# Flags of the attention made in convolution two, repeated for the heads turn by turn, and a new order of steps in the fused attention stages

## The chip, the core and the metric

The kernel runs on one core of a Trainium2 chip. The metric is the device time of one execution in microseconds. Five engines work at once and wait for each other by semaphores: TensorE (PE; its weight loads are shown apart as PEld), VectorE (DVE), ScalarE (ACT), GpSimd (POOL) and SyncE (SP, which here only issues transfers). Sixteen DMA engines carry out what the queues of SP, ACT and POOL issue.

## What is computed

A network on a graph of 6250 nodes and 106250 edges (sorted by destination `dst`, self loops among them), 128 features a node. Four blocks follow each other, each on a layer norm and ReLU of the sum so far:

```python
h = relu(layernorm(x)); x = x + L0(h)     # two weighted graph convolutions
h = relu(layernorm(x)); x = x + L1(h)     # attention, 4 node types, 8 edge types
h = relu(layernorm(x)); x = x + L2(h)     # one unweighted graph convolution
h = relu(layernorm(x)); x = x + L3(h)     # attention with 8 heads, then 5 hops, then a feed-forward
# L1: scores = sum(Q[dst] * (K[src] @ W_edge[type])) / sqrt(d) * mu[type]
#     attn = softmax over the edges of one dst;  out = segment_sum(V[src] * attn, dst)
# L3: e = sum(fh[src] * ft[dst] * attn_p) / D * log(in_deg)[dst]
#     a = exp(e - max) * sigmoid(gh[src] + gt[dst]) / sum;  5 times: f = 0.85 * segment_sum(f[src] * a) + 0.15 * fe
```

## The kernel before

The edges stand in 832 tiles of 128. Four tiles are a group (208 of them), four groups a turn (52 turns of 16 tiles). `turns` (L97) runs 51 turns as a loop and the last one written out.

**Stages.** `program` (L1837) calls, in order: two weighted convolutions (`aggregate_phase` with "edge"), `project_phase` "attention", `attend_phase` with one head, convolution three (`aggregate_phase` with no scale), `project_phase` "diffusion", `attend_phase` with eight heads and a gate, four hops (`aggregate_phase` with "heads"), the last steps. A `node_phase` stands between them. Stages end with a barrier of all engines.

**`aggregate_phase` (L213 to L416).** For each group SP loads the sources' indices (L278) once the ring of four groups is free (`summed`), POOL gathers 4 x 128 rows from the table (L289), ACT scales them by the edge's weight (L316; not in convolution three), PE multiplies them by a one-hot matrix of the destinations (L355), DVE adds the four results into `acc` at the windows of their destinations (L398) and builds the one-hot of two groups further on (L84). Ahead of the first turn DVE builds the first two one-hots, clears `ready_mark` and releases `added`. Convolution three has `beside=True`: ACT's queue copies `rowflags` eight times, once for each head, into `headflags`, two transfers of 6656 rows (L294 to L301).

**`project_phase` (L1438 to L1714).** It makes the tables of queries and keys, block after block of nodes. For "attention" each step of DVE makes `masked` (L1668) for PE, copies the turned keys `kT` (L1682) and then PE's product `kproj` to `kv` (L1685); SP stores `kv` (L1555). Beside the first six steps DVE makes the flags (`make_flags`, in parts 0 to 5, L1609 to L1648): for each place of an edge whether its neighbours, the first and the last edge of its tile have the same destination, as `rowflags` (`kept` in `env.acc`, `open_` in `env.SC`), and the like for tiles, `tileflags`. SP loads `sides` and `ends` for them ahead of `mu` (L1539, L1540) and stores the flags after the last key (`store_flags`, L1492 to L1499).

**`attend_phase` (L421 to L883).** A softmax over sorted edges without a second pass: for each turn a chain of steps on DVE, tied by the semaphore `chain`, finds running maxima (`top`), then running sums (`total`) over tiles of edges, with PE and ACT between: PE turns and spreads values (L596, L614, L565, L570), ACT copies the scores (`score_row`, L649), makes `ex` by an exponential (L678) and copies the weights of the turn before (`W`, L632 to L636). At the same time DVE multiplies the gathered rows of group g by `want` (L738, the product), adds the gate's terms (L761), reduces them to scores (L764), adds the sums of group g - 9 into `acc` (L723), and, in the gated stage, scales the rows of group g - 8 by `W` (L702, `scale_rows`), which stands ahead of the product. A turn has four such places, k = 0 to 3. At k = 1 and k = 3 the values that come back from other tiles are masked (`back_mine`, L747 and L758) and reduced to `carried` (L774 and L781), which the next steps take. In the gated stage SP waits for `flags_repeated` before its first load.

The order of the work is that of the code on each engine; nothing reorders it.

## Time and profile before

| | us |
|---|---|
| median of 3 runs | 11146.47 (11145.87 to 11148.07) |
| the profiled execution | 11134.53 |
| its span | 11132.7 |
| PE, PEld busy | 5337.8 (48%), 4454.2 (40%) |
| DVE busy | 5590.9 (50%) |
| ACT busy | 2448.2 (22%) |
| POOL busy | 7412.1 (67%) |

Times in the rows are microseconds from the start of the span, unless marked ns. A line number in a row is that of the kernel before. DMA share is the mean busy share of the sixteen DMA engines; PEclk is TensorE's granted clock as a share of its full speed, 1.0 of 2.4 GHz. An engine's wait is told with what ended it. Busy time of an engine over the whole span says little here, as the stages differ: a stage has to be looked at by itself. The stages that the change touches begin and end at: convolution two 1522.0 to 2573.7, projection "attention" 2659.9 to 2929.6, attention one 2929.6 to 4035.8, convolution three 4105.5 to 5187.1, attention two 5416.6 to 6583.3.

### The profile page before, as it was taken

Reading aid. Unit: us, or ns where it says so; the run is one execution under the profiler, and the core shown is the slowest. Engines: PE = TensorE matmul, PEld = TensorE weight load, DVE = VectorE, ACT = ScalarE, POOL = GpSimd, SP = SyncE. Lnnn points to the kernel's source line nnn. Section 1 sums busy time; section 2 is a strip of 40 time slices with the busy share of each in tenths; the row PEclk is TensorE's granted clock in tenths of the full one; section 3 lists DMA queues with packets and bytes.
Section 4 is the critical chain, followed back from the end, with each engine's and each line's share of the span. In section 5 each row is a group of like instructions: output and inputs, shape, how many; then the busy total and the mean of one; then the engine's idle time right before and its main releaser. Section 6 shows DMA issues by size and latency. Waiting matters only on the chain. (4 is left out here: it accounts for less than half of the span.)

```text
span 11132.7 us, 148365 instructions
## 1 busy us (share of the span) xinstructions
PE 5337.8 (48%) x24419; PEld 4454.2 (40%) x24419; DVE 5590.9 (50%) x17054; ACT 2448.2 (22%) x6677; POOL 7412.1 (67%) x8009
## 2 busy tenths in 40 slices
PE   3344444445777743443577754443444344444444
PEld 1233333333566643332466643333333333333333
DVE  7533333334477753334588864444444444444444
ACT  2322222223577740001465630000000000000002
POOL 6577767771377747774377747776777677767772
PEclk9999975556877765555677765555555555555556
DMA  1122222222555553221466642222222222222221
GB/s 28 35 53 53 53 55 53 53 53 97 200 159 158 158 117 83 53 53 40 135 172 169 170 120 53 53 53 57 53 53 53 57 53 53 53 57 53 53 53 38
DMA packets 944105, 880.00 MB, mean 79 GB/s; under 512 B 445670, under 2 KB 788304, under 8 KB 937458
## 3 DMA queue, kind: packets, MB, share of 16 engines
q0 software_dynamic: 266240, 603.67, 20.5%
q1 hardware_dynamic: 664148, 252.56, 8.9%
q10 hardware_dynamic: 13344, 20.50, 0.9%
q14 instruction: 347, 2.84, 0.1%
q8 instruction: 26, 0.43, 0.0%
HBM read 778.91 MB, written 117.36 MB: 81 GB/s over the span
## 5 line engine op out<-in xcount | busy, mean ns | idle before, releaser
L355 PE MATMUL sums<-onehot,rows 128*128 128x128 f32 x11648 | 3016.7, 441 | 4379.7 <-DVE rows L370 2488.4
L355 PEld LDWEIGHTS sums<-onehot,rows 128*128 128x128 f32 x11648 | 2593.0, 328 | 4804.1 <-DVE rows L370 2676.9
L289 POOL DMA_INDIRECT rows<-Ftab,idx x3328 | 3144.6, 945 | 1057.9 <-issue 1003.5
L398 DVE TENSOR_TENSOR acc<-acc,sums 128x128 f32 (+1 forms) x6240 | 1787.4, 286 | 2485.1 <-PE sums L355 1837.4
L289 POOL DMA_INDIRECT rows<-Htab,idx x2496 | 2358.4, 945 | 908.8 <-issue 617.1
L370 DVE TENSOR_TENSOR rows<-rows,W 128x512 f32<-128x512 f32 x832 | 575.9, 692 | 1869.0 <-DMA rows<-Ftab,idx 1869.0
L552 POOL DMA_INDIRECT big<-Ktab,idx x832 | 791.6, 951 | 574.5 <-DMA idx<-kidx_groups 324.4
L552 POOL DMA_INDIRECT big<-FTtab,idx x832 | 814.2, 979 | 463.6 <-issue 398.6
L84 DVE TENSOR_TENSOR onehot<-iota_near,dloc 128x512 f32<-128x512 f32 x1560 | 1064.1, 683 | 0.5 <-issue 0.2
L316 ACT ACTIVATE rows<-rows,eweight 128x128 f32<-128x128 f32 x1664 | 531.2, 390 | 1565.5 <-DMA rows<-Htab,idx 1565.5
L1209 ACT COPY staged<-acc 128x512 f32 (+1 forms) x28 | 17.3, 617 | 3280.8 <-PEq L1247 3222.1
L588 PE MATMUL want<-win,spread 128*128 128x128 f32 (+1 forms) x3328 | 677.7, 365 | 120.8 <-ACT spread L675 95.2
L603 PE MATMUL sums<-onehot,big 128*128 128x128 f32 x3328 | 661.3, 364 | 113.9 <-ACT big L657 97.4
L603 PEld LDWEIGHTS sums<-onehot,big 128*128 128x128 f32 x3328 | 605.7, 272 | 156.9 <-issue 117.7
L588 PEld LDWEIGHTS want<-win,spread 128*128 128x128 f32 x3328 | 572.2, 255 | 171.4 <-issue 137.6
L664 ACT ACTIVATE onehot<-iota,dloc 128x128 f32<-128x128 f32 x1664 | 527.8, 390 | 21.0 <-PEq L560 21.0
L723 DVE TENSOR_TENSOR acc<-acc,sums 128x128 f32 x1664 | 457.0, 275 | 41.5 <-issue 5.6
L1209 POOL COPY staged<-acc 128x512 f32 (+1 forms) x98 | 59.7, 612 | 456.4 <-PEq L1247 185.1
L675 ACT COPY spread<-flip 128x512 f32<-128x512 f32 x416 | 240.8, 579 | 482.0 <-PE flip L614 424.1
L330 POOL TENSOR_SCALAR onehot<-iota,places 128x128 f32<-128x128 f32 x416 | 242.8, 605 | 112.3 <-PE sums L352 61.6
L738 DVE TENSOR_TENSOR big<-big,want 128x512 f32<-128x512 f32 x416 | 279.9, 673 | 74.2 <-DMA big<-Ktab,idx 24.5
L764 DVE TENSOR_REDUCE score<-big 128x4 f32<-128x512 f32 (+1 forms) x416 | 281.6, 677 | 64.0 <-ACT ex L678 58.6
(241 smaller groups left out, 4990.7 us busy)
## 6 DMA issues: line engine op xcount, KB each, us to landing
win<-Dtab SPq DMA_DIRECT2D x832, 68.0 KB
win<-Qtab SPq DMA_DIRECT2D x832, 64.0 KB
rows<-Ftab,idx POOLq DMA_INDIRECT x3328
Ktab<-kv SPq DMA_DIRECT2D x49, 1024.0 KB
rows<-Htab,idx POOLq DMA_INDIRECT x2496
idx<-in_src_groups SPq DMA_DIRECT2D x1664, 2.0 KB
headflags<-rowflags ACTq DMA_DIRECT2D x2, 10010.0 KB, 93.3
big<-Ktab,idx POOLq DMA_INDIRECT x832
```

The source lines that it names most:

```text
L84: return nc.vector.tensor_tensor(out, columns.unsqueeze(1).to_broadcast([P, GT, P]), env.dloc[:, bass.ds(first_tile, GT)].unsqueeze(2).to_ ...
L289: nc.gpsimd.indirect_dma_start(rows[:, k, u, :], None, table, bass.IndirectOffsetOnAxis(ap=idx[:, k, u:u + 1], axis=0)).then_inc(fetched[k ...
L316: ins = nc.scalar.activation(rows[:, k, u, :], rows[:, k, u, :], ACT.Copy, scale=env.eweight[:, bass.ds(t + u, 1)])
L355: ins = nc.tensor.matmul(sums[:, k % BANKS, u, :], lhsT=rows[:, k, u, :], rhs=onehot[:, k, u, :], start=True, stop=True)
L370: nc.vector.tensor_tensor(v, v, w, ALU.mult).then_inc(scaled, 1)
L398: nc.vector.tensor_tensor(a, a, sums[0:M, k % BANKS, u, :], ALU.add).then_inc(added, 1)
L552: nc.gpsimd.indirect_dma_start(rows[:, slot(third, k), u, :], None, table, bass.IndirectOffsetOnAxis(ap=idx[:, k, u:u + 1], axis=0)).then_ ...
L588: ins = nc.tensor.matmul(want[:, (k + 1) % 2, u, 0:width], lhsT=spread[:, (k + 1) % 2, u, :], rhs=win[:, (k + 1) % RING, u, :], start=True ...
L603: ins = nc.tensor.matmul(sums[:, k % 2, u, :], lhsT=rows[:, slot(third + 1, k), u, width:full], rhs=onehot[:, slot(third + 1, k), u, :], s ...
L664: ins = nc.scalar.activation(onehot[:, at, u, :], env.iota[:, :], ACT.Abs, bias=env.dloc[:, bass.ds(n * GT + u, 1)], scale=-1.0)
L723: V.tensor_tensor(env.acc[:, col], env.acc[:, col], sums[:, (k + 1) % 2, u, :], ALU.add).then_inc(added, 1)
L764: V.tensor_reduce(score[:, k * GT:(k + 1) * GT, :], head_rows.rearrange("p u (h d) -> p u h d", h=H), AX.X, ALU.add).then_inc(scored, 1)
```

## The change

**Flags.** `make_flags` moves from the projection to `aggregate_phase`, called there with `flags="make"` for convolution two. It is one piece of 19 DVE instructions, after `ready_mark` and ahead of the first add; `kept` now lies in `env.den`, since `env.acc` takes the sums. SP loads `sides` and `ends` ahead of the first indices, and stores the flags after the last ones. `steps` in `project_phase` loses its `aside`.

**Repeats.** Convolution three has `flags="repeat"`: for each turn ACT waits for `summed` and issues two transfers of 128 rows. SP's wait for `flags_repeated` in attention two goes.

**Attention stages.** The product stands ahead of the scaling. The mask and the reduction of `carried` become two instructions, one for each side, that also write the sum of their output (`accum_out`). The steps that used `carried` move one place ahead, and with them `drop`, `new_top` and `fall` at k = 1 and the reciprocal of `total` at k = 3. The chain has 19 links instead of 21.

```diff
@@ aggregate_phase
+        if flags == "repeat":
+            @block.scalar
+            def _(act):
+                def body(turn, last):
+                    hold(act, env, summed, turn * RING + RING)
+                    for kind in range(2):
+                        act.dma_start(
+                            env.headflags[kind, bass.ds(turn * TURN * HEADS, TURN * HEADS), :].rearrange(
+                                "(t h) w -> t h w", h=HEADS),
+                            env.rowflags[kind, bass.ds(turn * TURN, TURN), :].unsqueeze(1).to_broadcast(
+                                [TURN, HEADS, FLAGW])).then_inc(repeated, 16)
+                turns(act, TURNS, body)
+                act.wait_ge(repeated, TURNS * 32)
...
             def _(sp):
+                if flags == "make":
+                    sp.dma_start(sides[:, :, :], env.ins["dst_sides"]).then_inc(sides_loaded, 16)
+                    sp.dma_start(ends, env.ins["dst_ends"].unsqueeze(0)).then_inc(sides_loaded, 16)
...
                 turns(sp, TURNS, body)
+                if flags == "make":
+                    for kind, made, rows_, tiles in ((1, kept_made, kept, tile_kept), (0, open_made, open_, tile_open)):
+                        sp.wait_ge(made, 1)
+                        sp.dma_start(env.rowflags[kind].rearrange("(b p) w -> p b w", p=P),
+                                     rows_.rearrange("p (b w) -> p b w", b=RB)).then_inc(flags_stored, 16)
+                        sp.dma_start(env.tileflags[kind:kind + 1, :, :],
+                                     tiles.rearrange("p (j t) -> p j t", j=3)).then_inc(flags_stored, 16)
+                    sp.wait_ge(flags_stored, 64)
...
-        if beside:
-            @block.scalar
-            def _(act):
-                for kind in range(2):
-                    act.dma_start(env.headflags[kind].rearrange("(t h) w -> t h w", h=HEADS),
-                                  env.rowflags[kind, 0:NT, :].unsqueeze(1).to_broadcast([NT, HEADS, FLAGW])
-                                  ).then_inc(env.flags_repeated, 16)
-                act.wait_ge(env.flags_repeated, 32)
...
+            if flags == "make":
+                make_flags(dve)
@@ attend_phase
-            if gated:
-                sp.wait_ge(env.flags_repeated, 32)
...
-                    if gated and is_group(a):
-                        dve.wait_ge(weights_copied, T - 1)
-                        scale_rows(a, third, k)
                     if is_group(g):
...
                         V.tensor_tensor(head_rows, head_rows, want[:, k % 2, :, 0:F], ALU.mult).then_inc(multiplied, 1)
+                    if gated and is_group(a):
+                        dve.wait_ge(weights_copied, T - 1)
+                        scale_rows(a, third, k)
...
                     if here and k == 1:
                         dve.wait_ge(runs_spread, c * 2 + 1)
-                        linked(V.tensor_tensor(back_mine[:, :, :], back, own, ALU.mult))
+                        for side in range(2):
+                            ins = V.scalar_tensor_tensor(out=back_mine[:, side, :], in0=back[:, side, :], scalar=1.0,
+                                                         in1=of_tile[:, :], op0=ALU.mult, op1=ALU.mult,
+                                                         accum_out=carried[:, side:side + 1])
+                        linked(ins)
...
                     if here and k == 3:
                         after_link()
-                        linked(V.tensor_reduce(carried[:, :], back_mine[:, :, :], AX.X, ALU.add))
+                        linked(V.scalar_tensor_tensor(out=total[:, :], in0=sum_flags[:, P + 1:2 * P + 1],
+                                                      scalar=carried[:, 0:1], in1=total[:, :], op0=ALU.mult, op1=ALU.add))
...
-            LINKS = 21 + (1 if gated else 0) + (1 if floor is not None else 0) + (1 if tiny else 0)
+            LINKS = 19 + (1 if gated else 0) + (1 if floor is not None else 0) + (1 if tiny else 0)
@@ project_phase
-                sp.dma_start(sides[:, :, :], env.ins["dst_sides"]).then_inc(sides_loaded, 16)
-                sp.dma_start(ends, env.ins["dst_ends"].unsqueeze(0)).then_inc(sides_loaded, 16)
...
-            if att:
-                store_flags(sp)
...
-            steps(dve, step, (lambda n: make_flags(dve, n)) if att else None)
+            steps(dve, step)
@@ program
-        aggregate_phase(nc, env, env.Htab, "edge", None, False)
+        aggregate_phase(nc, env, env.Htab, "edge", None, False, "make")
...
-        aggregate_phase(nc, env, env.Htab, None, None, False, True)
+        aggregate_phase(nc, env, env.Htab, None, None, False, "repeat")
```

On SP, the end of convolution two before (ISA rows are waits and register work):

```order
L278 ISA
L278 DMA idx<-in_src_groups 128x4
L99 REGISTER_ALU
L99 COMPARE_AND_BRANCH
L278 DMA idx<-in_src_groups 128x4 x4
```

and the same place now, the last turn of indices and what follows it:

```order
L309 DMA idx<-in_src_groups 128x4
L99 REGISTER_ALU
L99 COMPARE_AND_BRANCH
L309 DMA idx<-in_src_groups 128x4 x4
L315 DMA rowflags<-big 128x7x385
L317 DMA tileflags<-W 1x2688
L315 DMA rowflags<-big 128x7x385
L317 DMA tileflags<-W 1x2688
```

The four stores of the flags stand now behind the last indices of convolution two (`big` holds both `den` and `SC`).

On DVE, some of the first steps of the projection "attention" before:

```order
L1668 TENSOR_TENSOR masked<-big,nmask 128x512
L1682 COPY kT<-kflip 128x128
L1685 COPY kv<-kproj 128x8x128
L1639 TENSOR_TENSOR W<-big 1x895
L1640 TENSOR_TENSOR W<-big 1x896
L1641 TENSOR_TENSOR W<-W 1x896
L1668 TENSOR_TENSOR masked<-big,nmask 128x512
L1682 COPY kT<-kflip 128x128
L1685 COPY kv<-kproj 128x8x128
L1643 TENSOR_TENSOR W<-W 1x896
```

and now, from the first step on:

```order
L1669 TENSOR_TENSOR masked<-big,nmask 128x512 x4
L1683 COPY kT<-kflip 128x128
L1686 COPY kv<-kproj 128x8x128
L1669 TENSOR_TENSOR masked<-big,nmask 128x512
L1683 COPY kT<-kflip 128x128
L1686 COPY kv<-kproj 128x8x128
```

Between one key's copy to `kv` and the next `masked` there is nothing of the flags any more.

On DVE in attention two, k = 3 of a turn before, from the sums of runs to the share:

```order
L868 SCALAR_TENSOR_TENSOR runs_sum<-sum_tiles,small 8x16
L702 TENSOR_TENSOR big<-big,W 128x4x128
L738 TENSOR_TENSOR big<-big,want 128x4x128
L758 TENSOR_TENSOR back_mine<-small,of_tile 128x32
L761 TENSOR_TENSOR gate<-big,want 128x32
L764 TENSOR_REDUCE score<-big 128x32
L781 TENSOR_REDUCE carried<-back_mine 128x2
L723 ISA
L723 TENSOR_TENSOR acc<-acc,sums 128x128
L808 SCALAR_TENSOR_TENSOR total<-sum_flags,carried,total 128x128
L723 ISA
L723 TENSOR_TENSOR acc<-acc,sums 128x128
```

and the same place now:

```order
L937 SCALAR_TENSOR_TENSOR runs_sum<-sum_tiles,small 8x16
L801 TENSOR_TENSOR big<-big,want 128x4x128
L768 TENSOR_TENSOR big<-big,W 128x4x128
L829 SCALAR_TENSOR_TENSOR back_mine,carried<-small,of_tile 128x16 x2
L835 TENSOR_TENSOR gate<-big,want 128x32
L838 TENSOR_REDUCE score<-big 128x32
L856 SCALAR_TENSOR_TENSOR total<-sum_flags,carried,total 128x128
L789 ISA
L789 TENSOR_TENSOR acc<-acc,sums 128x128
L884 SCALAR_TENSOR_TENSOR total<-sum_flags,carried,total 128x128
L789 ISA
```

The product precedes the scaling, the pair of masked products also gives `carried`, and `total` takes it right after the scores, ahead of the add it followed before.

## Rows read from the trace of the kernel before

**Rows 1.** Windows: stretch, us, busy PE, PEld, DVE, ACT, POOL (count), PEclk, DMA share, GB/s.

```profile
1522.00:2573.70 1051.70, 431.59 (x1664) 370.42 (x1664) 365.01 (x1042) 265.63 (x832) 786.02 (x833) 0.50 0.21 52
2659.90:2929.60 269.70, 243.07 (x833) 138.07 (x833) 115.59 (x169) 98.61 (x147) 0.00 (x0) 0.96 0.53 213
2929.60:4035.80 1106.20, 783.37 (x4784) 669.97 (x4784) 794.11 (x3025) 772.46 (x2341) 791.57 (x832) 0.71 0.55 152
4105.50:5187.10 1081.60, 427.12 (x1664) 370.44 (x1664) 368.12 (x1042) 0.00 (x0) 786.02 (x832) 0.50 0.31 70
5416.60:6583.30 1166.70, 833.78 (x4836) 751.41 (x4836) 926.88 (x3441) 684.53 (x1664) 814.22 (x832) 0.74 0.63 165
```

**Rows 2.** Page, part 6, DMA issues: KB of one, median us to landing.

```profile
headflags<-rowflags ACTq DMA_DIRECT2D x2, 10010.0 KB, 93.3
```

**Rows 3.** Windows, the first 135.5 us of convolution three.

```profile
4105.50:4241.00 135.50, 40.38 (x158) 35.22 (x159) 35.21 (x99) 0.00 (x0) 77.80 (x83) 0.50 0.97 191
```

**Rows 4.** Timeline, DVE, projection "attention": start, us, line, out<-in, [idle before <-releaser].

```profile
2661.87 0.06 DVE L1623 MEMSET acc<- 128x7 f32 x1
...
2675.34 1.23 DVE L1685 COPY kv<-kproj 128x1024 f32<-128x1024 f32 x1 [3.91 <-PE kproj L1604]
...
2682.73 1.22 DVE L1685 COPY kv<-kproj 128x1024 f32<-128x1024 f32 x1 [2.14 <-PE kproj L1604]
...
2687.24 1.54 DVE L1648 TENSOR_SCALAR W<-W 1x2688 f32<-1x2688 f32 x1
...
2693.44 1.22 DVE L1685 COPY kv<-kproj 128x1024 f32<-128x1024 f32 x1 [3.86 <-PE kproj L1604]
...
2698.29 1.22 DVE L1685 COPY kv<-kproj 128x1024 f32<-128x1024 f32 x1 [2.82 <-PE kproj L1604]
```

**Rows 5.** The projection's end: SP's first flag store; GB/s from 2910 to 2930, 0.5 us each.

```profile
2916.61 0.39 SPq L1495 DMA_DIRECT2D rowflags<-acc  x1
...
GB/s 393 492 163 1 0 0 426 360 524 377 410 0 0 262 508 393 360 311 364 386 370 302 388 363 379 370 370 373 373 376 367 379 357 271 46 9 0 0 0 0
```

**Rows 6.** Timeline: SP's loads in the projection; DVE's first add in convolution two.

```profile
2654.11 1.19 SPq L1539 DMA_DIRECT2D sides<-in_dst_sides  x1
...
2655.67 0.36 SPq L1541 DMA_DIRECT2D mu<-in_L_gnn_mu  x1
...
1534.89 1.54 DVE L398 TENSOR_TENSOR acc<-acc,sums 128x128 f32 x4 [11.32 <-PE sums L355]
```

**Rows 7.** Timeline: SP's last index load in convolution two.

```profile
2549.15 0.33 SPq L278 DMA_DIRECT2D idx<-in_src_groups  x1
```

**Rows 8.** Page, part 5: the hops' gathers and DVE's products: busy us, mean ns, idle before.

```profile
L289 POOL DMA_INDIRECT rows<-Ftab,idx x3328 | 3144.6, 945 | 1057.9 <-issue 1003.5
...
L370 DVE TENSOR_TENSOR rows<-rows,W 128x512 f32<-128x512 f32 x832 | 575.9, 692 | 1869.0 <-DMA rows<-Ftab,idx 1869.0
```

**Rows 9.** Waits of DVE, attention two: who <- for whom: us in total, times, longest.

```profile
DVE big L702 <- ACT W L634: 62.4, 47, 3.6
DVE ex L755 <- ACT ex L678: 51.0, 40, 1.9
...
DVE big L738 <- DMA big<-FTtab,idx: 24.3, 11, 3.8
```

**Rows 10.** Timeline, DVE, attention two, the start of a turn.

```profile
6056.37 0.14 DVE L878 TENSOR_TENSOR ratio<-old_sum,new_sum 8x1 f32<-8x1 f32 x1
6057.68 0.69 DVE L702 TENSOR_TENSOR big<-big,W 128x512 f32<-128x512 f32 x1 [1.17 <-ACT W L634]
6058.29 0.68 DVE L738 TENSOR_TENSOR big<-big,want 128x512 f32<-128x512 f32 x1
6059.27 0.19 DVE L761 TENSOR_TENSOR gate<-big,want 128x32 f32<-128x32 f32 x1 [0.30 <-ACT score_row L649]
```

**Rows 11.** Groups by line, DVE, attention two, k = 3: busy us, mean ns, idle before.

```profile
L758 DVE TENSOR_TENSOR back_mine<-small,of_tile 128x32 f32<-128x32 f32 x52 | 9.0, 173 | 0.2 <-PE small L570 0.2
...
L781 DVE TENSOR_REDUCE carried<-back_mine 128x2 f32<-128x32 f32 x52 | 8.6, 165 | 0.0
```

More of the change, by code:

```diff
@@ L207, in _, with aggregate_phase @@
             link(V.tensor_tensor(env.W3[:, FG:FG + F], env.W3[:, FG:FG + F], vecs[:, 0, :], ALU.mult))
-def aggregate_phase(nc, env, table, scale, columns, clear, beside=False):
+def aggregate_phase(nc, env, table, scale, columns, clear, flags=None):
     with ExitStack() as ctx:
@@ L358, in _, with make_flags, link @@
             turns(pe, TURNS, body)
+        def make_flags(dve):
+            V = nc.vector
+            done = [0]
+            def link(ins):
+                done[0] += 1
+                ins.then_inc(chain, 1)
+                dve.wait_ge(chain, done[0])
+            kept_rows = kept.rearrange("p (b w) -> p b w", b=RB)
+            d = env.rowdstf
+            first, last = kept_rows[:, :, P + 1:2 * P + 1], kept_rows[:, :, 2 * P + 1:3 * P + 1]
+            single = tile_kept[:, 2 * NTR:3 * NTR]
+            V.memset(kept_rows[:, :, 0:1], 0.0)
+            V.memset(kept_rows[:, :, P:P + 1], 0.0)
+            V.memset(cont, 0.0)
+            V.tensor_tensor(kept_rows[:, :, 1:P], d[:, :, 1:P], d[:, :, 0:P - 1], ALU.is_equal)
+            V.tensor_tensor(first, d[:, :, :], d[:, :, 0:1].to_broadcast([P, RB, P]), ALU.is_equal)
+            V.tensor_tensor(last, d[:, :, :], d[:, :, P - 1:P].to_broadcast([P, RB, P]), ALU.is_equal)
+            dve.wait_ge(sides_loaded, 32)
+            V.tensor_copy(endsf, ends)
+            link(V.tensor_copy(sidesf[:, :, :], sides[:, :, :]))
+            V.tensor_tensor(met[:, :, 0:1], sidesf[:, :, 0:1], d[:, :, 0:1], ALU.is_equal)
+            V.tensor_tensor(cont[:, 1:NTR], endsf[:, 0, 1:NTR], endsf[:, 1, 0:NTR - 1], ALU.is_equal)
+            V.tensor_tensor(single, endsf[:, 0, :], endsf[:, 1, :], ALU.is_equal)
+            link(V.tensor_tensor(met[:, :, 1:2], sidesf[:, :, 1:2], d[:, :, P - 1:P], ALU.is_equal))
+            V.tensor_tensor(first, first, met[:, :, 0:1].to_broadcast([P, RB, P]), ALU.mult)
+            V.tensor_tensor(last, last, met[:, :, 1:2].to_broadcast([P, RB, P]), ALU.mult)
+            V.tensor_tensor(tile_kept[:, 0:NTR], single, cont[:, 0:NTR], ALU.mult)
+            link(V.tensor_tensor(tile_kept[:, NTR:2 * NTR], single, cont[:, 1:NTR + 1], ALU.mult))
+            link(V.tensor_copy(single, cont[:, 0:NTR]))
+            dve.sem_inc(kept_made, 1)
+            V.tensor_scalar(open_, kept, -1.0, BIG, ALU.add, ALU.mult)
+            V.tensor_scalar(tile_open, tile_kept, -1.0, BIG, ALU.add, ALU.mult).then_inc(open_made, 1)
         @block.vector
@@ L385, in _ @@
                     scale_rows(0, k)
+            if flags == "make":
+                make_flags(dve)
             def add_turn(turn, last, starts):
@@ L757, in body @@
                         dve.wait_ge(runs_spread, c * 2 + 2)
-                        linked(V.tensor_tensor(back_mine[:, :, :], back, own, ALU.mult))
+                        for side in range(2):
+                            ins = V.scalar_tensor_tensor(out=back_mine[:, side, :], in0=back[:, side, :], scalar=1.0,
+                                                         in1=of_tile[:, :], op0=ALU.mult, op1=ALU.mult,
+                                                         accum_out=carried[:, side:side + 1])
+                        linked(ins)
                     if is_group(g):
@@ L773, in body @@
                         after_link()
[L774 removed]
+                        linked(V.scalar_tensor_tensor(out=top[:, :], in0=max_flags[:, P + 1:2 * P + 1],
+                                                      scalar=carried[:, 0:1], in1=top[:, :], op0=ALU.add, op1=ALU.max))
                     if here and k == 2:
@@ L816, in body @@
                         after_link()
-                        linked(V.scalar_tensor_tensor(out=top[:, :], in0=max_flags[:, 2 * P + 1:3 * P + 1],
-                                                      scalar=carried[:, 1:2], in1=top[:, :], op0=ALU.add, op1=ALU.max))
+                        V.tensor_tensor(drop[:, :], top[:, :], score_row[:, :], ALU.subtract).then_inc(dropped, 1)
                     if here and k == 2:
@@ L1480, in project_phase, with steps @@
             WQKV, WE, mu = weights
[L1481 to L1501 removed]
+        def steps(engine, step):
             def at(pair, odd, n):
@@ L1515, in steps @@
                 step(at(n // 2, n % 2, n))
-                if aside is not None:
-                    aside(n + 1)
-            if aside is not None:
-                aside(2 * first + 1)
             with engine.Fori(first, last) as pair:
```

102 lines of the change are left out of this document (24 added, 78 removed).

## The prediction

> **What bounds the kernel now.** I read the stage table first [rows 1]: one line per stage, with the busy time of PE, PEld, DVE, ACT and POOL. All stages of edges walk the same 208 groups of four tiles, so they can be held against each other. Convolution two takes 1051.70 us while no engine but POOL is busy for more than 432 us, and POOL's 832 gathers fill 786.02 us of it, the rest being POOL's own gaps between them. That is the floor of a stage whose rows come by gathers. Convolution three gathers as many rows of the same table with the same 786.02 us of POOL and no scaling on ACT, and takes 1081.60: **29.9 us** over the floor. Attention one (POOL 791.57, DVE 794.11) lies 54.5 over it, attention two 115.0 over it with DVE at 926.88: there the chain of softmax steps on DVE, PE and ACT sets each turn of 16 tiles. The projection ahead of attention one (269.70 us) gathers nothing; its transfers move at 213 GB/s on average, and DVE is also busy with the flags.
>
> So every part of the change is judged in one stage: what leaves convolution three and the projection is time of the end, what enters convolution two may lie under POOL's gathers, and what changes in the attention stages counts only if it is on the chain.
>
> **Repeating the flags by turns.** Before, ACT's queue issues two transfers of 10 MB as convolution three starts [rows 2]. In its first 135.5 us the sixteen DMA engines are 0.97 busy at 191 GB/s, and POOL's 83 gathers there take 77.80 us [rows 3]: that is 0.937 each against 0.945 (786.02/832) over the stage, so the gather itself is not longer. But 83 gathers are 20.75 groups, which at the floor's pace (1051.70/208 = 5.06 a group) need 105 us. The lost 30 us stand here, in rows that land late; with the two transfers spread they go. A turn takes about 20 us; its two transfers now move 2 x 197 KB (16 tiles x 8 heads x 1540 B), 0.39 MB, or 2.1 us at 191 GB/s; with all 135.5 us spread over 52 turns it is at most 2.6 us of busy engines per turn. POOL runs up to four groups ahead of PE, some 20 us, so a gather that lands 2.6 us late finds the sums not yet waiting. I take the whole **-29.9**; the bounds are 0 (each turn's burst costs POOL 30/52 = 0.6 us after all) and -29.9. The wait in front of each pair queues nothing else: ACT has no other work in this stage [rows 1]. The last pair starts four groups ahead of PE's end, with more than 10 us to land. The wait on SP in attention two that goes was for transfers long over.
>
> **Flags out of the projection.** The 19 DVE instructions of the flags stand between 2661.87 and 2687.24 among the first keys. The copies of the keys to kv, which DVE owes PE, stand at 2675.34, 2682.73, 2693.44 and then 2698.29 [rows 4]. The last distance, without flags, is 4.85; the earlier ones exceed it by 2.54 and 5.86. Each of those copies waits for PE's kproj, and PE had waited for DVE's masked features, queued behind flags: so the **8.4 us** are flags on the path, and go. At the stage's end the two row stores and two small ones are issued from 2916.61 on, behind the last key store, and the engines stay at about 370 GB/s until some 2927 [rows 5]: 2 x 1.38 MB / 370 GB/s = **7.5 us** of transfer with nothing behind it. Together -15.9; bounds -8 (a store that another one replaces as the limit: the stage's own 0.53 DMA share speaks against it) and -18 (the first copy, too, came late).
>
> **Flags into convolution two.** SP issues the two loads of sides and ends ahead of its first index load. In the projection the same two took from 2654.11 to 2655.67 to issue [rows 6], and POOL's first gather waits for the indices: **+1.6** at the stage's head. On DVE the 19 instructions take 15.8 us in sum by the projection's rows (the first and the last of them in [rows 4]), and stand after the one-hots of groups 0 and 1 and ahead of the first add. That add stood at 1534.89, behind 11.32 us of waiting [rows 6]: DVE was free from 1523.6, the flags would end at 1539.4, and the add is 3 to 5 us late. What hides this: PE has the one-hots of two groups, POOL has four groups of buffers, 20 us, and one add plus one-hot takes about 2 us, so DVE is level again before PE needs group 2 at about 1534 + 10. Without that cover it would cost those 3 to 5 us once. The stores come after SP's last index load, 2549.15 [rows 7], 24.5 us ahead of the stage's end at 2573.70; 7.5 us of transfer, beside the last gathers, fit. Bounds: 0 and +5 at the head, 0 and +8 at the tail. I take 1.6.
>
> The Trainium skill ("SBUF — State Buffer", on the port pair that VectorE and GpSimd share) has a rule against this move: a VectorE instruction with two SBUF inputs or in a two-port mode locks GpSimd out for its whole length; in the projection POOL was idle, here it gathers. By that rule up to all 16 us of flags would be added; the trace speaks against it, since the gathers of the hops take 945 ns each beside 692-ns products of two SBUF operands, as they do in the convolutions without them [rows 8].
>
> **The attention stages.** Three edits. (a) In attention two the product comes ahead of the scaling. The scaling waited for W 47 times, 62.4 us in all; the gate row behind it then waits for the score row of ACT [rows 9, 10]. At the turn boundary of 6056: ratio 6056.37, then 1.17 us of waiting for W, scaling, product, 0.30 us more of waiting, gate at 6059.27 [rows 10]. With the product first it fills 0.61 us of the first wait; then scaling ends at 6058.29, and the gate still starts when ACT's score row comes, 6059.27, because that path (PE's rescale and transposes, ACT's two copies and its table load) hangs on the ratio and not on either product. The wait moves, and the turn keeps its length: **0**. What is now queued behind the product's own wait, for a gather (24.3 us in 11 [rows 9]), is the scaling and behind it PE's sums: those 11 were waited for by DVE before too, so nothing is added. (b) Chain steps one place earlier. The largest wait behind them is that for ex, 51.0 us in 40 [rows 9]; ex is ACT's, which copies the spread rows for the next groups and loads a table ahead of it, so an earlier drop finds ACT not free: **0**. (c) At k = 1 and k = 3, two of the four groups of a turn, one product and one reduction (173 and 165 ns, 52 of each at k = 3 [rows 11]) give way to two accumulating instructions of 16 columns. No row shows that form. The least one is a small DVE instruction, 0.14 us by the ratio [rows 10], the most the 0.173 of the product, both nearly hidden in a pipeline where starts lie 0.1 apart. From start to start the old pair is about 0.19; the new one lies between that and 2 x 0.173: 0 to +8 over 52 turns at k = 3, and at k = 1 the wait for ex takes it up. A pause before the share step, about 0.1 us a turn, goes with the add moved between: -5. I take **0** for the three, and for attention one too, whose POOL has no slack to give and whose chain, with one head, is shorter; bounds -6 and +15, since TensorE's granted clock in attention two has a mean of 0.74 [rows 1] between its two levels, 1.2 and 2.4 GHz, and a shifted step may change which one a transposition meets.
>
> **The sum.** -29.9 - 15.9 + 1.6 + 0 = **-44.2 us**. The profiled execution has a span of 11132.7 and took 11134.5, so 11090 for its like; the median of the runs shown is 11146.5, 0.1% above it, and the forecast against that is **11102**.
>
> **Rivals.**
> A, the reordered steps do shorten attention two: if the gate's wait is not bound by the ratio as I read it, the product fills W's wait in 47 turns at 0.61, -29, giving 11073. For it: W is the largest wait there, 62.4 us. Against it: the second wait directly behind.
> B, the move does less than it says: the bursts of each turn delay the gathers and half of the 30 us stays (+15), and the flag stores at the end of convolution two hold its last rows (+8): 11125. For it: busy engines did cost 30 us before. Against it: 2.6 us a turn under 20 us of slack.
> C, slower: the accumulating pair. It stands twice a turn on DVE, and at k = 3 in a stretch where DVE waits for nobody. A pair of p us costs 52 x (p - 0.19); all of the gain is gone at p = 1.04, and 11169, 0.2% slower than before, is reached at p = 1.47. Nothing in the rows has a DVE instruction of 16 columns at over 0.2 us, so this is weak.
> The Trainium skill ("VectorE: DVE Perf Modes", on two Vector instructions with no wait between them) says that an instruction that also writes its accumulator counts as two, itself and a read of the accumulator. By that, an estimate from the page with the 0.14 of the ratio makes the pair 4 x 0.14 = 0.56, and C gives 52 x 0.37 = +19, 11121; no row here shows it.
>
> **How the numbers follow.** Forecast 0.65, A 0.18, B 0.13, C 0.04. The range, 11066 to 11126, takes in A's 11073 less the 7 of the other low bounds, and B with the head's delay. A difference under 0.2% (22 us, 11124 to 11169) is what a measurement of this kernel can't tell from none. The forecast (-44) and A are faster nearly whole, B lies on the border, C beyond it: faster 0.86, same 0.10, slower 0.04.
>
> **What would show it.** In the changed kernel convolution three must take about 1052 us with its first 135 us like the rest; the kv copies stand about 4.85 apart from the first on, and the projection takes about 254; convolution two takes 1053, with its first add near 1540 and the group after it on time. Attention two stays at 1167 with a shorter wait for W and a longer one for the score row; an attention stage below 1145 says A. A conv-three stage above 1065 says B; accumulating instructions above 0.4 us each in the rows say C. I am wrong if the gain of convolution three reappears in the stage behind it, or if POOL's gathers in convolution two become longer than 0.945 us while DVE makes the flags.

## The result and the profile after

The changed kernel takes 11080.6 us (median of 4 runs, 11072.35 to 11085.0) against 11146.97 (4 runs): a ratio of 0.9939, interval 0.9926 to 0.9952, so 66 us less, between 53 and 83. The forecast was 11102, 44 us less, in a range of 11066 to 11126. The profiled execution after took 11072.35 with a span of 11070.7, 62 us less than that of before. The sum by stages is made on these two.

The stages after, in the order of [rows 1] (windows: stretch, us, busy PE, PEld, DVE, ACT, POOL (count), PEclk, DMA share, GB/s):

```profile
1522.10:2579.80 1057.70, 430.40 (x1664) 369.60 (x1664) 379.82 (x1061) 265.50 (x832) 791.28 (x832) 0.50 0.22 55
2665.30:2915.40 250.10, 240.06 (x833) 137.34 (x833) 100.80 (x149) 98.50 (x147) 0.00 (x0) 0.98 0.54 219
2915.40:4020.60 1105.20, 798.14 (x4784) 690.34 (x4784) 785.76 (x3233) 774.18 (x2342) 790.00 (x832) 0.69 0.55 152
4090.80:5141.50 1050.70, 427.19 (x1664) 370.48 (x1664) 365.10 (x1042) 0.00 (x0) 784.99 (x833) 0.50 0.30 72
5371.60:6525.00 1153.40, 822.34 (x4836) 740.20 (x4836) 926.58 (x3650) 684.54 (x1664) 815.63 (x832) 0.75 0.63 167
```

| stage | before | after | difference | forecast |
|---|---|---|---|---|
| convolution two | 1051.7 | 1057.7 | +6.0 | +1.6 |
| projection "attention" | 269.7 | 250.1 | -19.6 | -15.9 |
| attention one | 1106.2 | 1105.2 | -1.0 | 0 |
| convolution three | 1081.6 | 1050.7 | -30.9 | -29.9 |
| attention two | 1166.7 | 1153.4 | -13.3 | 0 |
| all else | | | -3.2 | 0 |
| span | 11132.7 | 11070.7 | -62.0 | -44.2 |

The -3.2 us of all else lie in the four hops, whose code is the same (1052.0 to 1052.6 us before, 1051.1 to 1052.1 after). Four of the five stages hold a reading each.

**Convolution three.** Its first 135.5 us, as in [rows 3], are now like the rest of the stage: the DMA engines are 0.31 busy instead of 0.97, and POOL has issued 107 gathers instead of 83.

```profile
4090.80:4226.30 135.50, 52.85 (x207) 46.03 (x208) 45.42 (x129) 0.00 (x0) 100.47 (x107) 0.50 0.31 72
```

By its packets, the pair of transfers of a turn now lasts 2.9 us in the mean (2.5 to 3.7); the two whole transfers before lasted 120 us together.

**The projection.** The copies to kv (DVE, timeline: start, us, line, out<-in, [idle before <-releaser]) answer to [rows 4]:

```profile
2678.39 1.22 DVE L1686 COPY kv<-kproj 128x1024 f32<-128x1024 f32 x1 [4.01 <-PE kproj L1646]
...
2683.24 1.22 DVE L1686 COPY kv<-kproj 128x1024 f32<-128x1024 f32 x1 [2.82 <-PE kproj L1646]
...
2688.15 1.23 DVE L1686 COPY kv<-kproj 128x1024 f32<-128x1024 f32 x1 [2.90 <-PE kproj L1646]
...
2692.99 1.22 DVE L1686 COPY kv<-kproj 128x1024 f32<-128x1024 f32 x1 [2.81 <-PE kproj L1646]
```

They stand 4.85, 4.91 and 4.84 apart from the first one on; before, the same three distances came to 22.95 us, now to 14.60, 8.35 less.

**Convolution two.** Here is what the forecast had refused. POOL's first gather before, the first gathers now (timeline), and DVE's flags beside them:

```profile
1524.80 0.97 POOL L289 DMA_INDIRECT rows<-Htab,idx  x1 [15.21 <-DMA idx<-in_src_groups]
```

```profile
1525.56 3.26 POOL L328 DMA_INDIRECT rows<-Htab,idx  x1 [16.40 <-DMA idx<-in_src_groups]
1529.12 1.68 POOL L328 DMA_INDIRECT rows<-Htab,idx  x1 [0.30 <-issue]
1531.11 0.94 POOL L328 DMA_INDIRECT rows<-Htab,idx  x1 [0.30 <-issue]
1532.36 1.69 POOL L328 DMA_INDIRECT rows<-Htab,idx  x1 [0.30 <-issue]
1534.35 1.70 POOL L328 DMA_INDIRECT rows<-Htab,idx  x1 [0.30 <-issue]
1536.36 2.81 POOL L328 DMA_INDIRECT rows<-Htab,idx  x1 [0.30 <-issue]
```

```profile
1526.59 1.07 DVE L409 TENSOR_TENSOR big<-rowdstf 128x896 f32<-128x896 f32 x1
1527.59 1.07 DVE L411 CAST big<-big 1x1792 f32<-1x1792 int32 x1
...
1528.90 1.07 DVE L414 TENSOR_TENSOR W<-big 1x895 f32<-1x895 f32 x1
...
1531.10 1.14 DVE L417 TENSOR_TENSOR big<-big,met 128x896 f32<-128x896 f32 x1
1532.15 1.08 DVE L418 TENSOR_TENSOR big<-big,met 128x896 f32<-128x896 f32 x1
...
1534.16 1.07 DVE L420 TENSOR_TENSOR W<-W 1x896 f32<-1x896 f32 x1
...
1536.03 1.56 DVE L423 TENSOR_SCALAR big<-big 128x2695 f32<-128x2695 f32 x1
1537.51 1.54 DVE L424 TENSOR_SCALAR W<-W 1x2688 f32<-1x2688 f32 x1
1539.47 1.54 DVE L467 TENSOR_TENSOR acc<-acc,sums 128x128 f32 x4 [0.42 <-PE sums L385]
```

A gather takes 0.94 us by itself. Five of the first six take 11.14 us instead of 4.7: **6.4 us lost**. Only the third, which began in the same moment as a TENSOR_TENSOR (L417), keeps its 0.94. The ends line up. The gathers at 1529.12, 1532.36 and 1534.35 end at 1530.80, 1534.05 and 1536.05, each 0.82 or 0.83 us after the end of a TENSOR_TENSOR that was running when they began (1529.97, 1533.23, 1535.23). The first and the last end 0.16 and 0.12 us after the CAST (1528.66) and the second TENSOR_SCALAR (1539.05). In front of the stage, the two added loads cost less than forecast: the first gather stands 3.5 us behind the stage's start, 2.8 before. (The 826 gathers after the first six are 1.1 us shorter in sum than before, so that the stage grows by 6.0.) The first add stands at 1539.47, as forecast, and no group after it is late by it; the stores, issued from 2555.67, end with the stage no later behind POOL than before (9.7 us from the last gather to the node phase, in both). Longer gathers beside the flags were one of the two signs by which the forecast said it would be wrong.

**Attention two.** DVE's waits (in us, times, longest) answer to [rows 9], to which belongs this line of before:

```profile
DVE gate L761 <- ACT score_row L649: 31.7, 43, 1.3
```

Now they are as follows; the start of a turn below them answers to [rows 10]:

```profile
DVE gate L835 <- ACT score_row L715: 58.0, 46, 1.8
...
DVE big L768 <- ACT W L700: 23.1, 42, 1.2
```

```profile
6003.76 0.14 DVE L947 TENSOR_TENSOR ratio<-old_sum,new_sum 8x1 f32<-8x1 f32 x1
6003.90 0.69 DVE L801 TENSOR_TENSOR big<-big,want 128x512 f32<-128x512 f32 x1
6005.05 0.69 DVE L768 TENSOR_TENSOR big<-big,W 128x512 f32<-128x512 f32 x1 [0.46 <-ACT W L700]
6006.66 0.19 DVE L835 TENSOR_TENSOR gate<-big,want 128x32 f32<-128x32 f32 x1 [0.92 <-ACT score_row L715]
```

From the ratio to the gate it is 2.90 us, and in [rows 10] it was 2.90: in these turns the wait for W has become a wait for the score row, to the hundredth. Over all turns the two waits together fell from 94.1 to 81.1 us, and the mean of that way from 3.71 to 3.61 us; kernels with one and the same order scatter as much (3.58 to 3.73, see below). The larger part of the gain is elsewhere in the turn. At k = 3 the new pair, then the reciprocal, stand so:

```profile
6000.02 0.15 DVE L829 SCALAR_TENSOR_TENSOR back_mine<-small,of_tile 128x16 f32<-128x16 f32 x1
6000.11 0.07 DVE L829 DVE_READ_ACCUMULATOR back_mine<-small,of_tile 128x1 f32 x1
6000.11 0.16 DVE L829 SCALAR_TENSOR_TENSOR back_mine<-small,of_tile 128x16 f32<-128x16 f32 x1
6000.21 0.07 DVE L829 DVE_READ_ACCUMULATOR back_mine<-small,of_tile 128x1 f32 x1
6000.21 0.17 DVE L835 TENSOR_TENSOR gate<-big,want 128x32 f32<-128x32 f32 x1
...
6001.82 0.93 DVE L903 RECIPROCAL total<-total 128x128 f32<-128x128 f32 x1
6002.68 0.22 DVE L789 TENSOR_TENSOR acc<-acc,sums 128x128 f32 x1
6002.83 0.27 DVE L920 SCALAR_TENSOR_TENSOR share<-ex,total 128x128 f32<-128x128 f32 x1
```

and in the kernel before the reciprocal's place was

```profile
6054.44 0.93 DVE L841 RECIPROCAL total<-total 128x128 f32<-128x128 f32 x1
6055.40 0.29 DVE L843 SCALAR_TENSOR_TENSOR share<-ex,total 128x128 f32<-128x128 f32 x1
6055.61 0.28 DVE L723 TENSOR_TENSOR acc<-acc,sums 128x128 f32 x1
```

The pair takes 0.19 us from its start to the gate, as the old pair of product and reduction did in two pieces. But what follows the reciprocal starts 0.86 us after it instead of 0.96, since the add does not need its result, and from the add's start to the next one's it is 0.15 instead of 0.20. From the end of the runs' sums to the end of the ratio a turn took 5.20 us before and takes 5.04 now (mean of 52 turns, worked out from their rows; the first 5.94 and 5.87, the last 4.28 and 4.03).

### The profile page after: what moved, and what is told of

It is laid out like the page before. It is cut to its first block and busy times, and to the rows that moved or that the text cites. A ratio compares the mean times of both kernels' runs of the same rounds, so it can differ in the third digit from the quotient of the medians.

```text
span 11070.7 us, 149197 instructions
## 1 busy us (share of the span) xinstructions
PE 5338.9 (48%) x24419; PEld 4463.0 (40%) x24419; DVE 5579.4 (50%) x17470; ACT 2449.5 (22%) x6677; POOL 7409.6 (67%) x8009
```

## The experiments

Two questions were open: which part of the change makes which stage, and what stopped the gathers.

**One part at a time.** Four kernels with the kernel before beside them (11127.49 us on that chip).

`e1_flags_moved` has the flags' part, with the repetition as two whole transfers:

```diff
             @block.scalar
             def _(act):
-                def body(turn, last):
-                    hold(act, env, summed, turn * RING + RING)
...
+                for kind in range(2):
+                    act.dma_start(env.headflags[kind].rearrange("(t h) w -> t h w", h=HEADS),
+                                  env.rowflags[kind, 0:NT, :].unsqueeze(1).to_broadcast([NT, HEADS, FLAGW])
+                                  ).then_inc(repeated, 16)
```

> Before with the flags alone moved: made and stored in convolution two as in the changed kernel, the heads' flags still repeated by two whole transfers at the head of convolution three, attention stages as before. If the parts simply add up: the projection falls by about 19.6 us (269.7 to 250.1) and convolution two grows by about 6.0 (1051.7 to 1057.7, its first two groups of gathers 6.4 us late in all), so -13.6 and about 11133. If the moved stores, not the instructions on DVE, were what convolution two pays for, its gathers would be late at its end and not in its first groups. Convolution three stays at 1081.6, attention two at 1167.

Measured: 11118.1 us, ratio 0.9993 (0.9983 to 1.0003); convolution two 1057.9, projection 250.3, convolution three 1080.2. The five gathers lose 6.4 us again. The parts add up in the stages (-13.2); as a whole the gain is within what the runs can tell.

`e2_repeat_by_turns` has the two transfers a turn and nothing else.

> Before with the repetition by turns alone; flags made in the projection as before, attention stages as before. If the 30 us of convolution three were the saturated engines alone, that stage falls from 1081.6 to about 1051 and the whole by 30 to 31, about 11116, and nothing else moves. If part of that gain came from the flags lying stored earlier, the stage stays above 1055. If the spread transfers cost the gathers something (0.6 us a turn, the rival of the prediction), it stays near 1081.

Measured: 11101.59 us, 0.9976 (0.9967 to 0.9986); convolution three 1050.6, convolution two 1050.6, projection 269.5. The 30 us are the spreading alone.

`e3_product_first` and `e4_chain_steps` are the two halves of the attention's part.

> Before with the product ahead of the scaling in attention two and nothing else. By the prediction's step the wait for W shrinks from 62 us to about 23 and the wait for the score row grows from 32 to about 58, and the way from the ratio to the next scan stays 3.46 us in a turn at the full clock; only the eight turns in which code is read again can gain some 0.3 us each, so attention two falls by 0 to 5 us and the whole is within 0.1% of before. By rival A it falls by 25 to 30 us.

> Before with the accumulating instructions and the chain's steps one place earlier in both attention stages, the scaling ahead of the product as before, and nothing else. In the changed kernel the stretch of DVE from the sums of runs to the ratio fell from 5.20 to 5.04 us (mean of 52 turns). If that is these steps, it shows here too and attention two falls by about 8 us, the whole to about 11138; the accumulating pair takes 0.19 us from start to start, as the old pair did. If the accumulator's read cost extra (the forecast's rival C), the stretch would be longer than 5.20. If the 13 us of attention two come from the shift of the phases of TensorE's clock alone, the stretch shortens and the stage does not.

Measured: the product's place 11126.74 us, 0.9999 (0.9989 to 1.0008), attention two 1160.6, waits of 21.1 us for W and 58.8 for the score row; the chain's steps 11113.01 us, 0.9989 (0.9979 to 0.9999), attention two 1154.1, and 5.00 us from the runs' sums to the ratio. So the chain's steps carry most of the gain. The product's place is worth nothing that the whole shows: its interval allows a gain of 12 us at the most, not rival A's 25 to 30, and the way from the ratio to the gate is 3.68 us in the mean of 50 turns, 3.71 before.

The stage itself scatters: with the old attention code it took 1166.7, 1170.2 and 1173.0 us (before, `e1`, `e2`), with the changed code 1149.8 to 1153.4 in six kernels (`after`, `e5`, `e7`, `e8`, `e9`, `e12`); the 1160.6 of `e3` lie between. One source of it shows in the traces: the way from the ratio to the gate takes at least 2.86 to 2.90 us where TensorE's granted clock is at its upper level, 2.4 GHz, and at least 3.88 where it is at 1.2, with the old order and with the new, so the mean (3.48 to 3.73) hangs on which level the turns meet. `e11_scaling_first` therefore asks the question from the other end: the changed kernel with the scaling put back ahead of the product.

> The changed kernel with the scaling put back ahead of the product in attention two, all else kept. If the product's place is worth nothing (the prediction's step), attention two stays between 1149 and 1157 and the whole within 5 us of the changed kernel; if it carries half of the 13 to 17 us, attention two takes 1160 or more and the whole 7 us more.

Measured: 11074.67 us (11065.81 to 11077.35) beside 11072.21 (11062.07 to 11074.18) for `e12_after_third`; attention two 1157.5. The wait for W is 69.5 us again, that for the score row 23.9. The stage is 4 to 8 us above the changed kernel's (`after`, `e8`, `e12`), at a granted clock of 0.77 instead of 0.74 to 0.75, the whole 2.5 above, inside the spread. Whether the product's place is worth 0 or some 8 us stays open; it isn't the 25 to 30 of rival A.

**What stops the gathers.** `e5_forms_beside_gathers` puts 12 instructions of one form beside the first gathers of six stages of the changed kernel:

```diff
+                for n in range(12):
+                    if probe == "two inputs":
+                        V.tensor_tensor(three[:, n, :], one[:, :], two[:, :], ALU.mult)
+                    if probe == "psum input":
+                        V.tensor_tensor(three[:, n, :], one[:, :], near[:, :], ALU.mult)
+                    if probe == "scalar":
+                        V.tensor_scalar(three[:, n, :], one[:, :], -1.0, 3.0, ALU.add, ALU.mult)
```

> The changed kernel with 12 added instructions of VectorE, 128 x 512, at the head of an aggregation, beside POOL's first gathers, another form in each stage: convolution one a product of two SBUF operands, convolution three a product with one operand in PSUM, hop one a TENSOR_SCALAR in SBUF, hop two a copy in SBUF, hop three a reduction in SBUF, hop four the product of two SBUF operands again. If gathers stand still while VectorE holds something that both need (theory), those that meet two SBUF operands are 0.2 to 0.8 us longer each than 0.945, the one or two that meet TENSOR_SCALAR or the copy 1 to 3 us, and those beside the PSUM operand or the reduction stay at 0.945; the stages of convolution one, hop one, two and four grow by 1 to 3 us, the others by under 0.3. If it was the two loads ahead of the indices, or any work of VectorE (rivals), then no form matters, or all do alike.

Measured: 11075.03 us (one run). With one operand in PSUM all gathers keep 0.94 to 0.97, and beside the reductions too. With two SBUF operands of 512 columns one gather of six takes 1.30 us (hop four) and one 1.08 (convolution one). Beside the copies in hop two three gathers take 1.03 to 1.09. Beside TENSOR_SCALAR in hop one, POOL's timeline is

```profile
6587.25 1.09 POOL L334 DMA_INDIRECT rows<-Ftab,idx  x1 [0.30 <-issue]
6588.64 1.09 POOL L334 DMA_INDIRECT rows<-Ftab,idx  x1 [0.30 <-issue]
6590.04 1.36 POOL L334 DMA_INDIRECT rows<-Ftab,idx  x1 [0.30 <-issue]
```

and that of DVE there

```profile
6585.65 4.33 DVE L466 TENSOR_SCALAR three<-one 128x512 f32<-128x512 f32 x12
6589.90 1.27 DVE L442 TENSOR_TENSOR rows<-rows,W 128x512 f32<-128x512 f32 x2
```

Form matters, as expected, but the size was wrong: 0.14 us for a gather beside instructions 0.36 us apart, not 1 to 3, and beside the products one gather of six, not each. The hops took 1052.4, 1052.8, 1053.7 and 1052.1 us, hardly beyond their scatter (1050.8 to 1052.6 without added work). What a gather loses is bounded by the instruction that is running, and the flags' instructions are long. The last of the three rows was not asked for: the stage's own products of two SBUF operands, L442, cost a gather 0.41 us once the added work had shifted them against it, and 0.97 in hop three.

Which gathers lose, the times of the single instructions tell. Apart from the flags' stage and the first gather of convolution one (1.17 us in every kernel here), thirteen gathers of `e5` take over 1 us. Each began 0.13 us or more into a product of two SBUF operands, a copy or a TENSOR_SCALAR. Twelve ended 0.81 or 0.82 us after that instruction did, and the thirteenth (1.91 us) as long after the product behind it. The gathers beside the added products that kept their 0.94 began within 0.01 us of a product's start (but for one, at the end of the last product): after the first late one the two engines run in step, two products in the 1.25 us from gather to gather.

That also explains the hops of the kernel before. There a product starts once its rows are in, 0.10 to 0.35 us after a gather has begun (804 of 832 products), and is over before the next gather:

```profile
7000.32 0.95 POOL L289 DMA_INDIRECT rows<-Ftab,idx  x1 [0.30 <-issue]
7000.64 0.69 DVE L370 TENSOR_TENSOR rows<-rows,W 128x512 f32<-128x512 f32 x1 [2.37 <-DMA rows<-Ftab,idx]
```

Of the 3328 gathers there three began while a product ran, none of them more than 0.03 us into it, and none took over 1 us. In the hops of the changed kernel five did; the two that began 0.06 and 0.08 us into the product took 1.45 and 1.43 us.

`e6_flags_from_psum` makes the same flags with one operand of each product and comparison in PSUM, and the constant too:

```diff
-            V.tensor_tensor(first, d[:, :, :], d[:, :, 0:1].to_broadcast([P, RB, P]), ALU.is_equal)
+            link(V.tensor_copy(d_near, d[:, :, :]))
+            V.tensor_tensor(first, d_near, d[:, :, 0:1].to_broadcast([P, RB, P]), ALU.is_equal)
...
-            V.tensor_scalar(open_, kept, -1.0, BIG, ALU.add, ALU.mult)
+            V.scalar_tensor_tensor(out=open_, in0=kept, scalar=-1.0,
+                                   in1=big_near[:, 0:1].to_broadcast([P, n_flags]), op0=ALU.add, op1=ALU.mult)
```

> The changed kernel with the flags made in convolution two out of other forms: one operand of each comparison and product lies in PSUM (copied there first), the two TENSOR_SCALAR become a SCALAR_TENSOR_TENSOR with the constant in PSUM, two small casts go to ScalarE. Same flags, some 19 us of VectorE instead of 16. By the theory the gathers keep 0.945 us, and convolution two takes 1051 to 1052 us instead of 1057.7: about 6 us less than the changed kernel as a whole. By the rival (loads, or any work of VectorE) it stays at 1057 to 1060. If the later first add (some 3 us) were no longer covered, the stage is longer although the gathers are not.

> The changed kernel itself on this chip, for comparison with the run above: convolution two 1057.7, convolution three 1050.7, attention two between 1145 and 1160, and 0.994 of the kernel before.

Measured: convolution two 1051.9 us against 1057.8 in `e8_after_again` beside it. POOL's first gathers are even, though DVE now works until 1540.79 on the flags and starts the first add 20.2 us into the stage, instead of 17.4:

```profile
1523.91 0.97 POOL L339 DMA_INDIRECT rows<-Htab,idx  x1 [15.99 <-DMA idx<-in_src_groups]
1525.18 0.95 POOL L339 DMA_INDIRECT rows<-Htab,idx  x1 [0.30 <-issue]
```

```profile
1537.85 2.94 DVE L441 SCALAR_TENSOR_TENSOR W<-W,iota_near 1x2688 f32<-1x2688 f32 x1
1540.71 1.52 DVE L486 TENSOR_TENSOR acc<-acc,sums 128x128 f32 x4
```

That settles the cause: neither the loads nor DVE's being busy, both of which are still there, but the operands' place and the form. As a whole nothing is won: 11072.61 us against 11072.56, as attention two took 1157.4 us against 1152.5. `e10_from_psum_again` repeats it:

> The changed kernel with the flags made from operands in PSUM, once more, to see whether the 5.9 us that convolution two won (1051.9 against 1057.8) show in the whole: in the first comparison attention two had taken 4.9 us more and the whole was level. If that was the scatter of attention two, this run is 3 to 8 us under the changed kernel beside it; if attention two is again 5 us longer, the two belong together and nothing is won.

> The changed kernel itself beside the two above: convolution two 1057.7, attention two 1150 to 1154, 0.994 of the kernel before.

Measured: 11070.62 us (11069.8 to 11071.29) against 11072.21; convolution two 1051.5, attention two 1156.6 against 1149.8. Twice a stage far behind the changed one was some 5 to 7 us longer with the same steps in it, and above all six kernels that share its code. The way from the ratio to the gate is longer there, 3.69 and 3.68 us in the mean against 3.53 to 3.63. Why stays open. No kernel here beats the changed one by more than the runs can tell.

**How long a burst the ring covers.** The forecast took a pair of transfers for hidden because it is shorter than the four groups that POOL runs ahead. Two kernels gather the repeats into longer bursts, of 4 and of 13 turns:

```diff
-                    hold(act, env, summed, turn * RING + RING)
+                    hold(act, env, summed, turn * (RING * 13) + RING)
...
-                turns(act, TURNS, body)
+                turns(act, TURNS // 13, body)
```

> The changed kernel with the heads' flags repeated every four turns, 13 pairs of transfers of 1.57 MB instead of 52 of 0.39. At the 191 GB/s of the saturated stretch a pair takes 8.2 us. If gathers are covered while a burst is shorter than the ring of four groups (20 us less the way of a group through the engines, 8 to 10 left), as the prediction had it, convolution three stays within 1 us of 1050.7. If the cover is smaller, each of 13 bursts costs something, up to 30 us in all.

> The changed kernel with the heads' flags repeated every 13 turns, four pairs of transfers of 5.1 MB. At 191 GB/s a pair holds the engines 27 us or more, longer than the ring of four groups covers. If the 30 us of the kernel before were gathers and indices that land late once a burst outlasts the ring, convolution three grows by 10 to 25 us over 1050.7 (0.22 us lost per us of burst beyond some 8, as over the 135 us of before). If it stays at 1051, the burst's length is not the cause, and the 30 us came from something at the stage's start alone.

Measured, one run each (windows of convolution three, of the first and of the second kernel):

```profile
4091.60:5142.90 1051.30, 416.87 (x1664) 364.11 (x1664) 363.77 (x1042) 0.00 (x0) 785.69 (x833) 0.51 0.31 72
```

```profile
4090.80:5174.60 1083.80, 426.24 (x1664) 369.90 (x1664) 365.21 (x1042) 0.00 (x0) 785.17 (x833) 0.50 0.32 70
```

By the packets of ACT's queue, the thirteen bursts of the first kernel last 8.2 to 9.9 us each and cost nothing. The four of the second last 31 to 33 us, somewhat longer than expected, and cost 33 us, 8 each: as much as the two whole transfers had cost, and more than the 10 to 25 expected. POOL's waits say where (groups by line, POOL, convolution three of the second kernel: busy us, mean ns, idle before and what ended it):

```profile
L328 POOL DMA_INDIRECT rows<-Htab,idx x832 | 785.1, 944 | 313.0 <-issue 209.5 <-PE sums L385 51.8 <-DMA idx<-in_src_groups 51.7
```

In the changed kernel that line has 280.1 us of idle time and 27.8 of it for the indices. Beyond the 0.3 us that POOL leaves between any two gathers, its pauses come to 33.0 us here, 30.1 before, 0.0 in the first kernel and 0.1 in the changed one: the whole loss. Such a pause, in the burst whose packets run from 4366.21 to 4398.76:

```profile
4379.65 0.95 POOL L328 DMA_INDIRECT rows<-Htab,idx  x1 [0.30 <-issue]
4384.84 0.94 POOL L328 DMA_INDIRECT rows<-Htab,idx  x1 [4.24 <-DMA idx<-in_src_groups]
```

The packets of SP's queue show two delays. The 2 KB of this group's indices land 8.4 us after their issue (4373.52), where 1.3 is the median of the stage; and they are issued late, 8.9 us after those of the group before instead of some 5, since PE had waited 6.8 us for rows and freed the ring late. In each of the three bursts inside the stage POOL keeps its pace for 14.4 to 14.6 us from the first packet on and then pauses. So the cover is some 14 us here, an estimate from these three bursts; the thirteen bursts stay under it. What a burst costs beyond that isn't one price: 8 us for some 18 here, 30 for the 120 of before.

## Why the prediction was right and where it wasn't

- **Convolution three, -29.9: right.** -30.9 measured, the whole of it in `e2` alone, and the cover of the ring confirmed by `e7` and `e9`. Besides the rows, which the forecast named, the indices land late.
- **The projection, -15.9: right in mechanism, small by 3.7.** The first copy to kv, which the forecast kept as a bound, came 15.25 us after the start of DVE's product that scales WE (2660.09 to 2675.34) before and comes 12.86 after it now (2665.53 to 2678.39): 2.4 more. The tail, from the last key's store on, is 8.9 shorter where 7.5 was taken from the transfer alone.
- **Convolution two, +1.6: wrong by the gathers' 6.4 us.** The failing step is the sentence that the trace speaks against the rule, "since the gathers of the hops take 945 ns each beside 692-ns products" [rows 8]. A mean over a stage is no such test. In the hops the product waits for the gathered rows, so it falls at one phase of the gathers' period and misses their starts: three of 3328 gathers met it, and those in its first 0.03 us. `e5` moved it and it hit. The Trainium skill ("SBUF — State Buffer", section "SBUF: two separate sides") has the port pair that VectorE and GpSimd share as a lock, held for the whole instruction by a VectorE instruction in a two-port mode or, against a GpSimd operation that reads SBUF, with two SBUF inputs. These rows agree: a late gather ends 0.82 us after the TENSOR_TENSOR that it met, 0.12 to 0.16 after the last CAST or TENSOR_SCALAR, and operands in PSUM cost nothing. The forecast's "up to all 16 us" was an upper end; 6.4 was lost, and the head took 0.7 instead of 1.6.
- **Attention two, 0: wrong for the chain's steps.** Edit (a) was read rightly as far as the runs can tell: 2.90 us before and after in a turn at the full clock, 3.71 and 3.68 in the mean (before, `e3`). In edit (c) the pause that goes was named and sized at 0.1 us a turn, -5, and then set off against a dearer pair; the pair costs 0.19 as before, and the pause with the shorter add behind it gives 0.16 to 0.20 a turn, 8 to 10 us of the 13.3. The rest lies within the scatter of the stage (1166.7 to 1173.0 with the old code, 1149.8 to 1153.4 with the new one).
- **Rival C** falls: a read of the accumulator does stand behind each instruction, as the Trainium skill's page "VectorE: DVE Perf Modes" (section "Two Vector instructions with no wait between them") has it, but its 0.07 us lie beside the next instruction, which starts 0.09 to 0.10 after the first. The estimate of 0.56 us a pair was three times too high, because it added durations that overlap. **Rival A** falls with `e3`, **rival B** with `e2`.

The two misses, +4.4 and -13.3, have opposite signs and hide a part of each other; with the -3.7 of the projection, the -3.2 of the hops and the -2.0 of attention one and convolution three the sum came out 18 us short of the profiled executions, 22 of the medians, inside the range. The measured 11080.6 lies nearer to rival A's 11073 than to the forecast, but not by A's step: that is chance.

## What to carry to other kernels

Work that is moved "under" another engine's floor is free only if the two don't hold each other up: when POOL's gathers set the pace, give VectorE one operand in PSUM (5.9 us in its stage here, though nothing in the whole), or move work that has two SBUF operands or a copy, cast or TENSOR_SCALAR in SBUF where nothing gathers. Test a suspected collision on rows that lie at a varying phase, not on a stage's mean. Spread a background copy into bursts shorter than the ring that hides them (8 to 10 us here were free, 31 to 33 were not), and put an independent instruction between a long one and the step that needs its result.

## What was not expected of the hardware

A gather by POOL of 0.94 us was stretched to 3.26 beside several instructions of VectorE in a row, while the gather that began in the same moment as a TENSOR_TENSOR (1531.11) kept its 0.94; a start 0.06 us into one was enough to lose 0.5. A burst of 32 us costs its victim 8 us and one of 9 us costs nothing. And one and the same attention stage lasted some 5 us longer when an earlier, unrelated stage had been changed (1156.6 and 1157.4 against 1149.8 to 1153.4 in six kernels), which the runs show twice and don't explain.
